# Attention's row in a new order on all engines, and the triangle product's operands in four 4-channel buffers

## The diff under test

Attention: the order of the work in a slot is new on TensorE, ScalarE and VectorE. The maxima are turned and copied in their own slot, the value product is made one slot earlier, the reciprocals are turned by TensorE at the start of the slot after, and the two weighted products stand together near the end. The computation is the same, with the same instructions and sizes.

Product: the two 8-channel buffers per operand become four 4-channel buffers, each with a semaphore of its own, refilled as soon as its 4 channels have been used. One DMA now brings both j-tiles of 4 channels where it brought one j-tile of 8; bytes and number of transfers are the same, and what lies together in DRAM for one partition goes from 4 KB to 2 KB. Attention's semaphores are allocated by hand and given back after a barrier of all engines.

```diff
@@ attention_layer, VectorE @@
+                    maximum(0)
                     if s.has(-3):
                         dve.wait_ge(recip_turned, s.row(-2))
                         wait(dve, proj_done, s.row(-3))
                         nc.vector.tensor_tensor(attT[:], bank_o[:, SUM], heads[:, OUT], ALU.mult).then_inc(att_set, 1)
-                    maximum(0)
                     maximum(1)
+                    if s.has(2):
+                        ...
+                        dve.wait_ge(hi_split, s.row(3))
+                        nc.vector.tensor_tensor(parts[b][:, K_LO:Q_LO - 1:Q_LO - K_LO, :], ..., ALU.subtract).then_inc(lo_split, 1)
+                    maximum(2)
                     if s.has(-3):
                         ...
                         nc.vector.tensor_tensor(y[b][:], bank_v[:, QT * D:2 * QT * D].rearrange("p (t c) -> p t c", t=QT), x_bias[b][:],
                                                 ALU.add).then_inc(y_set, 1)
-                    maximum(2)
                     if s.has(4):
                         ...
                         last.then_inc(stats_set, 1)
-                    if s.has(2):
-                        ...
-                        dve.wait_ge(hi_split, s.row(3))
-                        nc.vector.tensor_tensor(parts[b][:, K_LO:Q_LO - 1:Q_LO - K_LO, :], ..., ALU.subtract).then_inc(lo_split, 1)
+                    maximum(3)
+                    if s.has(0):
+                        ...
+                        nc.vector.tensor_copy(max_hl[b][:, :, 0:2 * H:2], row_max[b][:]).then_inc(max_hi_set, 1)
+                        dve.wait_ge(max_hi_set, s.row(1))
+                        nc.vector.tensor_tensor(max_hl[b][:, :, 1:2 * H:2], row_max[b][:], max_hl[b][:, :, 0:2 * H:2], ALU.subtract).then_inc(max_split, 1)
                     if s.has(-2):
                         dve.wait_ge(sums_turned, s.row(-1))
                         nc.vector.reciprocal(recip[:], bank_o[:, SUM]...).then_inc(recip_set, 1)
-                    maximum(3)
-                    if s.has(0):
-                        ...
                     if s.has(4):
                         ...
                         last.then_inc(mean_set, 1)
@@ attention_layer, ScalarE @@
-                    if s.has(-1):
-                        act.wait_ge(maxT_done, s.row(0))
-                        nc.scalar.activation(packed[s.buf(-1, 4)][MAX_ROWS, :, QUERIES, :], ..., ACT.Copy, scale=-1.0).then_inc(neg_max_set, 1)
                     if s.has(2):
                         ...
                         nc.scalar.activation(parts[s.buf(2)][:]..., ACT.Identity).then_inc(hi_split, 1)
                     exps(0)
-                    if s.has(-2):
-                        act.wait_ge(pv_done, s.row(-1))
-                        wait(act, att_set, s.row(-2))
-                        nc.scalar.activation(heads[:], bank_o[:], ACT.Identity).then_inc(heads_copied, 1)
                     exps(1)
-                    if s.has(1):
-                        act.wait_ge(v_done, s.row(2))
-                        wait(act, pv_done, s.row(-2))
-                        nc.scalar.activation(v[s.buf(1, 4)][:], ..., ACT.Identity).then_inc(v_copied, 1)
                     exps(2)
                     if s.has(3):
                         ...
                         nc.scalar.activation(zT[s.buf(3)][:], bank_T[:, 0:T], ACT.Identity, bias=one_col[:, 0:1]).then_inc(zT_copied, 1)
                     exps(3)
+                    if s.has(-2):
+                        act.wait_ge(pv_done, s.row(-1))
+                        wait(act, att_set, s.row(-2))
+                        nc.scalar.activation(heads[:], bank_o[:], ACT.Identity).then_inc(heads_copied, 1)
+                    if s.has(0):
+                        act.wait_ge(maxT_done, s.row(1))
+                        nc.scalar.activation(packed[s.buf(0, 4)][MAX_ROWS, :, QUERIES, :], ..., ACT.Copy, scale=-1.0).then_inc(neg_max_set, 1)
+                    if s.has(2):
+                        act.wait_ge(v_done, s.row(3))
+                        wait(act, pv_done, s.row(-1))
+                        nc.scalar.activation(v[s.buf(2, 4)][:], ..., ACT.Identity).then_inc(v_copied, 1)
@@ triangle_product @@
-    ab_v = ab.rearrange("t p h (n q) i c -> n h t p (q i c)", q=QB)
+    QB = 4 // CI
+    ab_v = ab.rearrange("t p h (n q) i c -> n h p t (q i c)", q=QB)
...
-        a_in = [sb(f"a_in{i}", [P, JT, QB, P, CI]) for i in range(2)]
-        b_in = [sb(f"b_in{i}", [P, JT, QB, P, CI]) for i in range(2)]
+        a_in = [sb(f"a_in{i}", [P, JT, QB, P, CI]) for i in range(2 * BH)]
+        b_in = [sb(f"b_in{i}", [P, JT, QB, P, CI]) for i in range(2 * BH)]
...
-                    for t in range(JT):
-                        sp.dma_start(a_in[buf][:, t].rearrange("p q i c -> p (q i c)"), ab_v[block_at, ih, t]).then_inc(ab_loaded[buf], 16)
-                        sp.dma_start(b_in[buf][:, t].rearrange("p q i c -> p (q i c)"), ab_v[block_at + NB, kh, t]).then_inc(ab_loaded[buf], 16)
+                    sp.dma_start(a_in[buf][:].rearrange("p t q i c -> p t (q i c)"), ab_v[block_at, ih]).then_inc(ab_loaded[buf], 16)
+                    sp.dma_start(b_in[buf][:].rearrange("p t q i c -> p t (q i c)"), ab_v[block_at + NB * BH, kh]).then_inc(ab_loaded[buf], 16)
...
-                    if j % 2 == 0 and quarter < QUARTERS and not (last and quarter == QUARTERS - 1):
-                        buf = j // 2
-                        sp.wait_ge(p_done, it * (2 * BH) + (quarter * NB + buf + 1) * BH)
-                        if last:
-                            load_ab(quarter + 1, buf, buf)
-                        else:
-                            load_ab(quarter, it * 2 + (buf + 2), buf)
+                    if quarter < QUARTERS and not (last and quarter == QUARTERS - 1):
+                        for buf in banks_of(it, j):
+                            sp.wait_ge(p_done, it * (2 * BH) + (quarter * NB * BH + buf + 1))
+                            if last:
+                                load_ab(quarter + 1, buf, buf)
+                            else:
+                                load_ab(quarter, it * (2 * BH) + (buf + 2 * BH), buf)
...
-                    buf, half = j // BH, j % BH
-                    if half == 0:
-                        pe.wait_ge(ab_loaded[buf], (it + (quarter * ITS + 1)) * (2 * JT * 16))
+                    pe.wait_ge(ab_loaded[j], (it + (quarter * ITS + 1)) * (2 * 16))
@@ pair_stack @@
-    attention_layer(nc, x, x_at, at_ln_g, at_ln_b, w_qkv, b_qkv, w_proj, b_proj)
+    attention_sems = attention_layer(nc, x, x_at, at_ln_g, at_ln_b, w_qkv, b_qkv, w_proj, b_proj)
+    nc.all_engine_barrier()
+    nc.clear_and_free_semaphores(attention_sems)
```

More of the change, by code:

```diff
@@ L41, in bank @@
             return ctx.enter_context(nc.psum_tensor("at_" + name, [P, 512], F32))
+        sems = []
         def sem(name):
-            return ctx.enter_context(nc.semaphore("at_" + name))
+            sems.append(nc.alloc_semaphore("at_" + name))
+            return sems[-1]
         ident, one_col = sb("ident", [P, P]), sb("one_col", [P, 1])
@@ L254, in slot @@
                         nc.vector.tensor_tensor(attT[:], bank_o[:, SUM], heads[:, OUT], ALU.mult).then_inc(att_set, 1)
-                    maximum(0)
                     maximum(1)
+                    if s.has(2):
+                        b = s.buf(2)
+                        dve.wait_ge(hi_split, s.row(3))
+                        if s.has(0):
+                            dve.wait_ge(packed_moved[s.buf(0, 4)], (s.turn(0, 4) + 1) * (16 * PACK_DMAS))
+                        nc.vector.tensor_tensor(parts[b][:, K_LO:Q_LO - 1:Q_LO - K_LO, :], bank_kq[:].rearrange("p (a t) -> p a t", a=2),
+                                                parts[b][:, K_HI:Q_HI + 1:Q_HI - K_HI, :].bitcast(F32), ALU.subtract).then_inc(lo_split, 1)
+                    maximum(2)
                     if s.has(-3):
@@ L270, in slot @@
                         last.then_inc(stats_set, 1)
-                    if s.has(2):
-                        b = s.buf(2)
-                        dve.wait_ge(hi_split, s.row(3))
-                        if s.has(0):
-                            dve.wait_ge(packed_moved[s.buf(0, 4)], (s.turn(0, 4) + 1) * (16 * PACK_DMAS))
-                        nc.vector.tensor_tensor(parts[b][:, K_LO:Q_LO - 1:Q_LO - K_LO, :], bank_kq[:].rearrange("p (a t) -> p a t", a=2),
-                                                parts[b][:, K_HI:Q_HI + 1:Q_HI - K_HI, :].bitcast(F32), ALU.subtract).then_inc(lo_split, 1)
+                    maximum(3)
+                    if s.has(0):
+                        b = s.buf(0)
+                        if s.has(4):
+                            dve.wait_ge(stats_set, s.row(5))
+                        dve.wait_ge(row_max_set, s.row(1) * H)
+                        nc.vector.tensor_copy(max_hl[b][:, :, 0:2 * H:2], row_max[b][:]).then_inc(max_hi_set, 1)
+                        dve.wait_ge(max_hi_set, s.row(1))
```

(91 more changed lines are left out.)

5 lines of the change are left out of this document (removed).

## What the kernel has to compute

```python
# layer 0: attention within each row, z is (1, 256, 256, 128)
zn = (z - mu) * jax.lax.rsqrt(var + EPS) * ln_g + ln_b
qkv = (zn @ w_qkv + b_qkv).reshape(B, L1, L2, 3, H, hd)
q, k, v = (qkv[..., 0, :, :], qkv[..., 1, :, :], qkv[..., 2, :, :])
attn = jax.nn.softmax(jnp.einsum('brqhd,brkhd->brhqk', q, k) * scale, axis=-1)
out = jnp.einsum('brhqk,brkhd->brqhd', attn, v).reshape(B, L1, L2, D)
z = z + out @ w_proj + b_proj
# layer 1: twice, idx 0 outgoing, idx 1 incoming
zn = _layer_norm(z, ln_in_w, ln_in_b)
a = jax.nn.sigmoid(zn @ w_ag + b_ag) * (zn @ w_ap + b_ap)
b = jax.nn.sigmoid(zn @ w_bg + b_bg) * (zn @ w_bp + b_bp)
p = jnp.einsum('bijc,bkjc->bikc', a, b)      # incoming: 'bjic,bjkc->bikc'
p = _layer_norm(p, ln_out_w, ln_out_b) @ w_z + b_z
z = z + p * jax.nn.sigmoid(zn @ w_g + b_g)
```

## Where the time went without the edit

| | before |
|---|---|
| median of 3 runs | 4658.23 us (4652.24 to 4668.85) |
| profiled execution, its own time | 4654.56 us |
| span of the profiled execution | 4652.8 us |
| mean granted TensorE clock, share of full speed | 0.97 |
| busy: PE, PEld, DVE, ACT, POOL | 89%, 71%, 67%, 69%, 41% |
| DMA: moved, mean rate | 910.16 MB, 196 GB/s |
| packets: all, under 512 B, under 2 KB, under 8 KB | 663122, 49056, 413088, 658848 |

### Its profile

One profiled execution on the slowest core, in us unless ns is written; L12 is line 12 of the kernel. 1 busy time (PEld: TensorE's weight loads), 2 busy tenths in 40 slices (PEclk: granted clock), 3 DMA queues, 4 the chain that ended last, 5 costly groups with the idle time before them and its releaser, 6 DMA issues. The chain is left out here.

```text
span 4652.8 us, 121302 instructions
## 1 busy us (share of the span) xinstructions
PE 4122.8 (89%) x35360; PEld 3284.5 (71%) x35360; DVE 3103.8 (67%) x10981; ACT 3231.0 (69%) x6214; POOL 1889.9 (41%) x3120
## 2 busy tenths in 40 slices
PE   6999999999999999997999669999769995799997
PEld 4666666666666666665777569989657784799986
DVE  4555555555555555555999408887979992388888
ACT  4666666666666666665999537667769993477776
POOL 4333333333333333332444204454544440155555
PEclk9999999999999999998999789999989997899999
DMA  4555555555555555554777779999337776799973
GB/s 107 142 144 144 142 142 143 144 145 145 143 142 143 144 145 144 144 142 109 215 227 217 218 281 312 311 310 313 118 114 220 233 248 229 286 319 317 313 251 116
DMA packets 663122, 910.16 MB, mean 196 GB/s; under 512 B 49056, under 2 KB 413088, under 8 KB 658848
## 3 DMA queue, kind: packets, MB, share of 16 engines
q1 hardware_dynamic: 662944, 908.26, 65.3%
HBM read 471.87 MB, written 234.88 MB: 152 GB/s over the span
## 5 line engine op out<-in xcount | busy, mean ns | idle before, releaser
L248 DVE TENSOR_REDUCE at_row_max<-at_bank_s 128x2 f32<-128x512 f32 x1024 | 671.7, 677 | 843.6 <-PE at_bank_s L363 817.3
L312 ACT ACTIVATE at_pT<-at_bank_sT 128x512 f32<-128x512 f32 x1024 | 609.6, 595 | 129.4 <-PE at_bank_sT L375 110.0
L211 POOL TENSOR_TENSOR at_x_bias<-at_x_res,at_proj_bias 128x256 f32<-128x256 f32 x256 | 187.3, 732 | 1024.0 <-DMA at_x_res<-in_x 1016.7
L375 PE MATMUL at_bank_sT<-at_packed 128*128 128x256 f32 x2048 | 480.9, 316 | 0.0
L363 PE MATMUL at_bank_s<-at_packed 96*128 96x256 f32 x2048 | 400.4, 297 | 6.4 <-DMA at_packed<-at_parts 4.6
L216 POOL TENSOR_SCALAR at_xn<-at_x_in,at_mean_var,at_rstd 128x128 f32<-128x128 f32 x512 | 404.4, 799 | 0.5
L375 PEld LDWEIGHTS at_bank_sT<-at_packed 128*128 128x128 f32 x2048 | 310.9, 190 | 106.5 <-issue 106.3
L363 PEld LDWEIGHTS at_bank_s<-at_packed 96*128 96x128 f32 x2048 | 295.6, 190 | 113.3 <-issue 104.8
L324 ACT ACTIVATE at_parts<-at_bank_kq 128x1024 fp32r<-128x1024 f32 x256 | 262.2, 1024 | 128.8 <-PE at_bank_kq L410 128.8
L341 ACT ACTIVATE at_zT<-at_bank_T,at_one_col 128x256 f32<-128x256 f32 x256 | 121.3, 474 | 302.0 <-PE at_bank_T L446 302.0
L706 ACT ACTIVATE pi_xn<-pi_x_in,pi_rstd_shift 128x128 f32<-128x128 f32 x512 | 296.0, 589 | 22.0 <-POOL pi_rstd_shift L620 22.0
(11 more groups left out here) (206 smaller groups left out, 11292.4 us busy)
## 6 DMA issues: line engine op xcount, KB each, us to landing
at_packed<-at_parts SPq DMA_DIRECT2D x1024, 192.0 KB, 3.3
ab<-po_ab_out SPq DMA_DIRECT2D x16, 4096.0 KB, 23.3
to_a_in<-ab SPq DMA_DIRECT2D x128, 512.0 KB, 5.8
to_b_in<-ab SPq DMA_DIRECT2D x128, 512.0 KB, 6.6
ab<-pi_ab_out SPq DMA_DIRECT2D x16, 4096.0 KB, 23.4
ti_a_in<-ab SPq DMA_DIRECT2D x128, 512.0 KB, 5.8
ti_b_in<-ab SPq DMA_DIRECT2D x128, 512.0 KB, 6.7
at_x_in<-in_x SPq DMA_DIRECT2D x256, 128.0 KB, 2.9
```

The source lines that it names most:

```text
L211: nc.gpsimd.tensor_tensor(x_bias[b][:], x_res[b][:], proj_bias[:].rearrange("p (a c) -> p a c", a=1).to_broadcast([P, QT, D]), ALU.add).th ...
L248: nc.vector.tensor_reduce(row_max[s.buf(0)][:, :, h], bank_s[h % 2][:].rearrange("p (t k) -> p t k", t=QT), AX_X, ALU.max).then_inc(row_ma ...
L312: nc.scalar.activation(pT[s.buf(-1)][pair][:, t, :, :].rearrange("p h q -> p (h q)"), bank_sT[t][:], ACT.Exp, scale=SCALE).then_inc(p_set, 1)
L375: last = nc.tensor.matmul(bank_sT[t][:, i * T:(i + 1) * T], packed[b][:, h, KEYS, t * P:(t + 1) * P], packed[b][:, h, QUERIES, :], start=T ...
```

## On the chip

Change in run time: -1.7%.

| | before | after |
|---|---|---|
| median, 4 runs each on one chip | 4661.14 us | 4578.75 us (4577.66 to 4583.35) |
| ratio | | 0.9826 [0.9806, 0.9846] |
| span of the profiled execution | 4652.8 us | 4581.5 us |
| attention, from the start to the first transposition of the outgoing projection | 2179.4 us | 2174.1 us |
| outgoing product: first operand product to first store (the first quarter, and the start of the epilogue) | 128.4 us | 101.7 us |

A forecast was written before the change was run, and what follows sets the result against it. Attention was taken as bound by TensorE, the product's first quarter as held back by late buffer refills. Terms: 4658 - 50 - 13 (attention) - 20 (product) + 5 (barrier) = 4580 us, range 4505 to 4665.

The forecast's parts named there:

- attention was to give 63 us: Attention, all rows: 50 us from 0.2 us less wait per row, and 13 us from weighted products standing together.
- the product was to give 20: Triangle product, first quarter: refilling four buffers after each half saves 10 us per layer, 20 in both.
- TensorE's wait of 0.50 us per row for the reciprocals was to shrink to 0.2 us: Attention: turning and reciprocal, with two handovers, against a score product of about 0.35 us; 0.2 us of wait stays.
- 8.20 less 0.25: Attention, per row of 8.2 us: 0.2 us less wait, and perhaps 0.05 us from adjacent weighted products.
- 0.1 us per row of new wait, for the copy of the heads: Attention: only the maxima and the value product are left as cover behind that copy, so 0.1 us of new wait.
- 10 us less per layer: Product, first quarter: fuller queues from refilling after each half, less a part eaten by shorter packets; 10 us per layer.
- about 90: Product, first quarter: 105 us would become about 90 at the 0.97 that full queues could reach.
- the guess that 2 KB pieces would eat part of the gain: Product, first quarter: packets of 2 KB for 4 KB lower the full-queue rate, leaving 10 us less per layer.
- even: Product, middle quarters: shorter packets pushing queues to the limit and x loads getting through sooner cancel; no net change.
- The loss feared there: Product, three middle quarters, near 480 us per layer: queues at their limit lose 5%, 50 us in all.
- The barrier, 5 us: The new barrier was to add 5 us to the kernel.
- The other side, 4700 us: Middle quarters lose 50 us and attention's wait only moves to the heads' copy: 4700 us; slower had chance 0.11.

## Looking back

### Why the prediction was right in its sum and wrong in its terms

The prediction said 4580 us, 4505 to 4665, and 4578.75 us was measured. The agreement in the sum is chance: attention was to give 63 us and gave 5 with the barrier's cost in it (9 against a kernel with the old order and the same barrier), the product was to give 20 and gave about 70. Too much by some 50 us in one term met too little by some 50 in the other.

**The main cause.** The gain of 82 us is the finer handling of the product's operands: with attention's order left as before, the kernel took 4588.37 us where before took 4654.45, 66 us less. It is both the finer refill and the finer waiting. Refilling two buffers together (4603.35 us) cost 25 us, waiting for two together (4598.64 us) 20 us, and doing both put the kernel back at 4652.26 us, all of the gain.

**Attention: TensorE's wait of 0.50 us per row for the reciprocals was to shrink to 0.2 us.** The wait was read rightly and vanished, from 129.6 us to 0.9 over all rows. What an undisturbed row gains was even undersized: it took 7.72 us, where 8.20 less 0.25 had been forecast.

**Attention: 0.1 us per row of new wait, for the copy of the heads.** That wait was in 4 rows, 2.6 us in all. The new wait was elsewhere, for the normalised x, 87.2 us in 116 rows, and this is the step that failed: the prediction looked for successors only among the pieces beside the one removed. TensorE's transposition of the normalised x had moved ahead in the slot, and GpSimd normalises only after adding the bias to `x_res`, the row of x read again for the residual sum. SyncE issues that load behind four packed transfers, and it now lands up to 1.2 us late. Before, GpSimd waited 4 us in each row for the same load:

```profile
POOL at_x_bias L211 <- DMA at_x_res<-in_x: 1016.7, 253, 8.2
```

This idle time cost nothing, but what followed it was ready only 0.31 us before TensorE came for it, and TensorE came 0.50 us late because of the reciprocals. So by an estimate from that row of the trace, only 0.31 of the 0.50 us could have been gained before TensorE met the chain of `x_res`, even with the transposition left in its place. Issuing that load after the first packed transfer instead made attention 105.9 us shorter and the kernel 4476.16 us.

**Product, first quarter: "10 us less per layer".** The direction was right, the size low: the stretch up to the first store fell from 128.4 to 101.7 us in the outgoing layer, 26.7 us, and from 128.9 to 99.5 us in the incoming, 29.4 us. Three things made the forecast low. One is the sum itself: 105 us at a queue share of 0.78 become 84 us at 0.97, not "about 90", so 21 us were to be had ahead of any deduction. The second is the guess that 2 KB pieces would eat part of the gain, taken from 331 GB/s for a full queue in the last quarter against 372 in the first. In the kernel after, 1 MB of such pieces takes 2.71 us again and again, 387 GB/s. So the size alone does not explain the lower rate of the last quarter. Half of what that quarter moves is stores, which may be the cause; no run tried it. The third is the clock. With both operations in pairs TensorE stands idle for up to 5.3 us, the granted clock falls to 0.83 on average (its two levels are 1.2 and 2.4 GHz), and behind a wait of 4.43 us the products of a pair of buffers took 6.04 us, where they took 4.03 behind a wait of 0.21. So the buffers are freed later, and the queues are busy for 0.75 of the time. Eight needless matmuls ahead of each wait brought the clock to 1.00, the DMA rate from 267 to 321 GB/s, and 20.4 us. The rest of the loss, some 50 us, stays at full clock; the late refill with the wait for both buffers is what is left to explain it. The Trainium skill, in "TensorE: Matmul & The Clock Gate", section "HAM oscillation — how this bites in real kernels", describes one half of this loop: waits for DMA between groups of matmuls throttle TensorE, and each next group starts cold. The trace agrees, with a granted clock of 0.79 before and 0.97 after, and with the 6.04 us behind the long wait. In this kernel a cold group also holds its buffers longer, and so delays the next transfer.

Why either fine grain alone keeps two thirds of the gain can be read from the waits: with refill in pairs TensorE's longest wait for operands in the outgoing layer is 1.5 us, with waiting in pairs 2.6, and the DMA share stays at 0.97 and 1.01. With neither it is 5.3 us and 0.75.

**Product, middle quarters: "even".** They gained 12.1 us in the outgoing layer and 5.4 in the incoming. The loss feared there, queues at their limit by shorter pieces, did not come; what was named beside it, smaller bursts that let the x loads through, did: VectorE's waits for x, 31.3 and 26.4 us in the two layers, are gone, and refilling in pairs brings 22.4 and 21.5 of them back. That these waits were what the middle quarters lost is not shown: with them back, the middle quarters grew by 6.1 us in one layer and by 0.4 in the other.

**The barrier, 5 us.** The forecast gave no source for this figure. With attention's old order and the barrier, attention ended 3.8 us later than before. One profile of each, so only the size agrees.

**The other side, 4700 us: the middle quarters lose 5%, and attention's wait only moves.** The time did not come, but the second half is what happened, with the wait moving to another engine than was named.

Open: how much of the first quarter's 26.7 us the clock holds when only one of the two pairings is there, whether the same early load of `x_res` would change anything in the old order, and what the middle quarters gained by; none of these was tried. A small cost of the 2 KB pieces is not ruled out either: with both pairings the first window had 267 GB/s at a share of 0.75, 356 for a full queue, against 373 before, while the stretch up to the first store was 2.9 us longer than before in the outgoing layer and 0.5 us shorter in the incoming.

### What to carry to other kernels

When an order of work moves one engine's need forward, follow every input of the moved piece back through its engine's whole program, and look first at engines that idle long for a transfer today. Measure from the end of that chain to the instruction that uses it: this distance, here 0.31 us, and not the idle time, here 4 us, is what the new order can spend. In a DMA-bound stretch, look at the granted clock beside the DMA share: if both are low, TensorE's gaps and the late refills may feed each other. In this kernel the loop could be broken at either end: finer refill alone or finer waiting alone kept about two thirds of the product's 74 us, and filler work, which changes neither, gave 20. And when a forecast sum comes true, still compare its terms by stage before the method is trusted.

### What the runs showed of the hardware

Reads in pieces of 2 KB ran at 387 GB/s in windows of 20 us in the first quarter of the kernel after. By the share shown there, 1.05, that is 369 GB/s for a full queue, about as much as the 372 of the 4 KB pieces before, reckoned in the same way. The Trainium skill, in "DMA: Bandwidth & Descriptors", section "Specifications", puts the limit of a core's HBM traffic at about 358 GB/s. By the section "Measured (HBM→SBUF, 128 partitions, SWDGE, issued from GpSimd)" of the same page of the Trainium skill, that is the share of each core when both cores of an HBM domain stream. This kernel runs on one core, and its 387 GB/s are above that share. The table "Specifications" of the Trainium skill also has 512 B as the smallest transfer for full rate; the 2 KB pieces lie above it, and nothing here speaks against it.

```profile
2685.00:2705.00 20.00, 15.84 (x119) 14.32 (x118) 0.00 (x0) 7.52 (x8) 0.00 (x0) 1.00 1.05 388
2705.00:2725.00 20.00, 15.78 (x118) 14.46 (x119) 0.00 (x0) 8.28 (x8) 0.00 (x0) 1.00 1.05 387
```

Two buffers in turn, from the timeline of the same kernel:

```profile
2713.42 2.15 PE L1135 MATMUL to_bank_p<-to_b_in,to_a_in 128*128 128x128 f32 x16 [0.56 <-DMA to_b_in<-ab]
...
2716.13 2.15 PE L1135 MATMUL to_bank_p<-to_b_in,to_a_in 128*128 128x128 f32 x16 [0.56 <-DMA to_b_in<-ab]
```

Gaps of 0.56 us behind every 2.15 us of matmuls, as the kernel after has them there, left the granted clock at 1.00; with waits in pairs, gaps of 1.7 to 2.1 us, most behind 4.0 us of matmuls, it was 0.91 and 0.85 in two of four windows of 20 us.
